# The key mask of 64-wide self attention: added by VectorE with the row maximum in place of TensorE matmuls

## The edit

The mask matmuls go, and each score matmul starts its own half of the bank. VectorE takes, for each of the two query tiles of a head, one `tensor_tensor_reduce`: it adds the mask row to the scores, scales the sum by -1, writes it to the SBUF tile of the probabilities and reduces it by minimum to the negated row maximum. ScalarE takes the exponential of that tile in place, with a scale of -1. The score banks are free once the maxima are taken, so TensorE waits for `maxed` where it waited for `exped`, and the wait of ScalarE for the tile of probabilities moves to VectorE. Cross attention is as before.

```diff
--- before.py
+++ after.py
@@ -1055,20 +1055,15 @@
             def score(k, p):
                 b, g, _ = place(k, 2 * p)
                 if k:
-                    pe.wait_ge(exped, 4 * (k - 1) + 2 * p + 2)
+                    pe.wait_ge(maxed if masked else exped, 4 * (k - 1) + 2 * p + 2)
                 else:
                     pe.wait_ge(tfree, 2 * nu if p else nu)
-                if masked:
-                    for u in range(2):
-                        r = slice(u * DH, (u + 1) * DH)
-                        pe.matmul(scores[2 * p + u][:, :].rearrange("p (t k) -> p t k", t=QT), c.lead[r, :], c.m_key[r, b:b + 1, :].to_broadcast([DH, QT, S]),
-                                  start=True, stop=False)
                 for t in range(QT):
                     for u in range(2):
                         r = slice(u * DH, (u + 1) * DH)
                         mm = pe.matmul(scores[2 * p + u][:, t * S:(t + 1) * S],
                                        c.qT[r, g, (b * QT + t) * P:(b * QT + t + 1) * P], c.kT[r, g, b * S:(b + 1) * S],
-                                       start=not masked, stop=(t == QT - 1 or not masked))
+                                       start=True, stop=True)
                         if t == QT - 1:
                             mm.then_inc(scored, 1)
 
@@ -1180,6 +1175,15 @@
                 dve.wait_ge(exped, 4 * k + s + 1)
                 dve.reciprocal(c.pair_inv[:, k % 2, s, :], c.pair_sum[:, k % 2, s, :]).then_inc(inverted, 1)
 
+            def mask_and_max(k, s):
+                b, _, _ = place(k, s)
+                if k >= 2:
+                    dve.wait_ge(turned, 4 * (k - 2) + s + 1)
+                for t in range(QT):
+                    least = dve.tensor_tensor_reduce(probs(k, s)[:, t, :], scores[s][:, t * S:(t + 1) * S], c.m_key[:, b, :],
+                                                     -1.0, -LOWEST, ALU.add, ALU.min, c.pair_nmx[:, k % 2, s, t:t + 1])
+                least.then_inc(maxed, 1)
+
             def copy(k, s):
                 dve.wait_ge(turned, 4 * k + s + 1)
                 if s == 0 and k:
@@ -1222,8 +1226,11 @@
                 if i < n:
                     for s in range(4):
                         dve.wait_ge(scored, 4 * i + s + 1)
-                        dve.tensor_reduce(c.pair_nmx[:, i % 2, s, :], scores[s][:, :].rearrange("p (t k) -> p t k", t=QT),
-                                          AX.X, ALU.max, negate=True).then_inc(maxed, 1)
+                        if masked:
+                            mask_and_max(i, s)
+                        else:
+                            dve.tensor_reduce(c.pair_nmx[:, i % 2, s, :], scores[s][:, :].rearrange("p (t k) -> p t k", t=QT),
+                                              AX.X, ALU.max, negate=True).then_inc(maxed, 1)
                         if i == 1 and s % 2:
                             value_out(4 if s == 1 else 6)
                         if i == 0 and s == 1:
@@ -1295,11 +1302,12 @@
                 if i < n:
                     for s in range(4):
                         act.wait_ge(maxed, 4 * i + s + 1)
-                        if i >= 2:
+                        if i >= 2 and not masked:
                             act.wait_ge(turned, 4 * (i - 2) + s + 1)
                         for t in range(QT):
-                            ex = act.activation(probs(i, s)[:, t, :], scores[s][:, t * S:(t + 1) * S], ACT.Exp,
-                                                bias=c.pair_nmx[:, i % 2, s, t:t + 1],
+                            p = probs(i, s)[:, t, :]
+                            ex = act.activation(p, p if masked else scores[s][:, t * S:(t + 1) * S], ACT.Exp,
+                                                bias=c.pair_nmx[:, i % 2, s, t:t + 1], scale=-1.0 if masked else 1.0,
                                                 accum_out=c.pair_sum[:, i % 2, s, t:t + 1])
                         ex.then_inc(exped, 1)
                         if i == 1 and s % 2:
```

## The computation

```python
sim = jnp.einsum('bhid,bhjd->bhij', q, k)
if mask is not None:
    sim = jnp.where(mask[:, None, None, :], sim, -jnp.finfo(sim.dtype).max)
attn = jax.nn.softmax(sim, axis=-1)
out = jnp.einsum('bhij,bhjd->bhid', attn, v)
...
for l in range(L):
    x = attention(h, h, Wq[l], Wk[l], Wv[l], Wo[l], bo[l], pe_q, pe_q, mask) + x
    x = attention(h, chunked_seq, cWq[l], cWk[l], cWv[l], cWo[l], cbo[l], pe_q, pe_k, None) + x
```

## Baseline

| what | value |
|---|---|
| time, median of 3 runs | 1367.29 us (1366.02 to 1367.43) |
| the profiled execution's own time | 1366.68 us |
| its span in the trace | 1364.8 us |
| TensorE matmul busy | 1206.1 us, 88% |
| TensorE weight load busy | 790.5 us, 58% |
| VectorE busy | 882.2 us, 65% |
| ScalarE busy | 699.4 us, 51% |
| GpSimd busy | 300.3 us, 22% |
| row maxima of the 64-wide stages (L1225) | 256 instructions of VectorE, 160.1 us |
| mask matmuls (L1064) | 128 matmuls of TensorE, median 386 ns each |

### Profiler output for the unedited kernel

One profiled execution on the slowest core, in us unless ns is written; L12 is line 12 of the kernel. 1 busy time (PEld: TensorE's weight loads), 2 busy tenths in 40 slices (PEclk: granted clock), 3 DMA queues, 4 the chain that ended last, 5 costly groups with the idle time before them and its releaser, 6 DMA issues. The chain is left out here.

```text
span 1364.8 us, 23803 instructions
## 1 busy us (share of the span) xinstructions
PE 1206.1 (88%) x8298; PEld 790.5 (58%) x8314; DVE 882.2 (65%) x2703; ACT 699.4 (51%) x1937; POOL 300.3 (22%) x600
## 2 busy tenths in 40 slices
PE   1888788989999989989989989989999878897895
PEld 0354566755766756756746756746657644344584
DVE  2568546677767667677577678487677466567531
ACT  0466332327737547647448558458467235653232
POOL 2300000002604403405204405205216000001335
PEclk9998888999999999999989999999999988999997
DMA  5200000020010020010020010100000050001043
GB/s 153 84 1 1 1 0 1 1 78 3 1 63 1 1 79 1 1 63 1 12 69 1 1 63 1 60 21 1 1 1 1 3 160 1 1 1 36 17 112 30
DMA packets 41554, 38.65 MB, mean 28 GB/s; under 512 B 3561, under 2 KB 34847, under 8 KB 41436
## 3 DMA queue, kind: packets, MB, share of 16 engines
q1 hardware_dynamic: 31708, 31.44, 7.3%
q0 software_dynamic: 3280, 2.44, 1.2%
q10 hardware_dynamic: 6448, 3.24, 0.9%
HBM read 34.15 MB, written 3.96 MB: 28 GB/s over the span
## 5 line engine op out<-in xcount | busy, mean ns | idle before, releaser
L1256 POOL TENSOR_SCALAR probsT<-probsT,pair_inv 128x256 f32<-128x256 f32 x256 | 117.5, 484 | 695.3 <-DVE pair_inv L1181 695.3
L1225 DVE TENSOR_REDUCE pair_neg_max<-bank 128x2 f32<-128x512 f32 x256 | 160.1, 682 | 40.7 <-PE bank L1069 40.7
L1187 DVE COPY probsT<-bank 128x512 f32<-128x512 f32 x192 | 127.5, 677 | 57.9 <-PE bank L1089 57.9
L1301 ACT ACTIVATE roped<-bank,pair_neg_max 128x256 f32<-128x256 f32 x256 | 117.8, 486 | 36.4 <-DVE pair_neg_max L1225 36.4
L1301 ACT ACTIVATE probsT<-bank,pair_neg_max 128x256 f32<-128x256 f32 x256 | 117.7, 485 | 35.6 <-DVE pair_neg_max L1225 35.5
L1256 POOL TENSOR_SCALAR roped<-roped,pair_inv 128x256 f32<-128x256 f32 x256 | 117.3, 485 | 79.7 <-DVE pair_inv L1181 79.7
L1069 PE MATMUL bank<-kT,qT 64*128 64x256 f32 x1024 | 130.7, 383 | 0.0
L1104 PE MATMUL bank<-probsT,v_tok 128*64 128x256 f32 x1024 | 124.6, 385 | 0.0
L1069 PEld LDWEIGHTS bank<-kT,qT 64*128 64x128 f32 x1024 | 95.5, 187 | 23.2 <-issue 6.9
L1136 PE MATMUL bank<-w_attn,xT 128*128 128x512 f32 x192 | 97.2, 635 | 13.1 <-PEq L1485 6.1
L961 DVE TENSOR_REDUCE neg_max_heads<-bank 128x2 f32<-128x512 f32 x128 | 79.5, 683 | 34.7 <-PE bank L885 33.9
(11 more groups left out here) (353 smaller groups left out, 2254.7 us busy)
## 6 DMA issues: line engine op xcount, KB each, us to landing
w_attn<-in_L_xattn_Wq SPq DMA_DIRECT2D x4, 512.0 KB, 4.0
w_attn<-in_L_xattn_Wk SPq DMA_DIRECT2D x4, 512.0 KB, 5.0
w_attn<-in_L_xattn_Wv SPq DMA_DIRECT2D x4, 512.0 KB, 6.3
w_attn<-in_L_xattn_Wo SPq DMA_DIRECT2D x4, 512.0 KB, 7.2
ew<-in_L_xattn_ff_w SPq DMA_DIRECT2D x8, 256.0 KB, 2.9
w_attn<-in_L_xattn_cWq SPq DMA_DIRECT2D x4, 512.0 KB, 3.5
w_attn<-in_L_xattn_cWk SPq DMA_DIRECT2D x4, 512.0 KB, 4.9
w_attn<-in_L_xattn_cWv SPq DMA_DIRECT2D x4, 512.0 KB, 6.3
```

What stands on the lines that cost most here:

```text
L1187: dve.tensor_copy(c.probsT[:, s, :], turn_bank(4 * k + s)[:, :]).then_inc(copied, 1)
L1225: dve.tensor_reduce(c.pair_nmx[:, i % 2, s, :], scores[s][:, :].rearrange("p (t k) -> p t k", t=QT), AX.X, ALU.max, negate=True).then_inc( ...
L1256: done = pool.tensor_scalar(p, p, c.pair_inv[:, k % 2, s, t:t + 1], 1.0, ALU.mult, ALU.mult)
L1301: ex = act.activation(probs(i, s)[:, t, :], scores[s][:, t * S:(t + 1) * S], ACT.Exp, bias=c.pair_nmx[:, i % 2, s, t:t + 1], accum_out=c.p ...
```

## Measured

The kernel now needs 0.54% less time.

The changed kernel takes 1357.97 us (median of eight runs, 1355.89 to 1363.02), the kernel before 1366.08 us in eight runs beside it: ratio 0.9946, 95% interval 0.993 to 0.9961, so 5 to 10 us less. The profiled execution of the changed kernel took 1360.46 us and spans 1358.6 us, 6.2 us less than the span before.

A forecast was written before the change was run, and what follows sets the result against it. TensorE was taken to set the pace of masked iterations; 0.24 to 0.34 us gained in each of 32 made 7.7 to 10.9 us, less a little at stage ends: 1359.5 us, 8 times in 10 between 1355.5 and 1366.

The forecast's parts named there:

- four mask matmuls: TensorE, steady masked iteration: removing them cuts 6.23 us to the unmasked 5.89 us, 0.34 us less, if nothing else limits.
- VectorE would have room: VectorE, masked iteration: eight fused instructions take 2.9 to 3.0 us, just about using up 0.47 us idle before first copy.
- up to 0.1 us of lateness: First copy of transposed probabilities: lateness beyond VectorE's idle time lengthens each iteration, leaving 0.24 to 0.34 us gained.
- 32 iterations: Four masked stages of eight iterations, all counted as gaining: 7.7 to 10.9 us in all.
- Earlier scores: TensorE, masked stages: score banks come free after the maximum, not the exponential; pays only in first iterations, no size given.
- The ends of the stages: Ends of masked stages: a little less gain, as ScalarE and not TensorE ends the chain; no size given.
- The other side: VectorE beside busy GpSimd: fused instructions every 0.45 us, iterations some 0.35 us longer, kernel about 1378 us; chance of slower 0.13.

## Review

### Why the prediction was right, and where its sum was off

**What made the kernel faster.** In the steady part of a masked stage TensorE runs without a gap (busy 37.27 of 37.28 us before, 34.99 of 35.00 us after), and its four mask matmuls take 0.34 us of each iteration: 6.23 us with them, 5.89 us without. That is the cause of the gain, and it was forecast so. With the matmuls taken out and nothing else changed an iteration took 5.89 us; with them put back beside the new VectorE work it took 6.23 us. Both hold whichever way VectorE takes its maximum.

**That VectorE would have room.** The forecast: eight fused instructions at 0.36 to 0.38 us, so VectorE reaches the first copy of transposed probabilities 0.4 to 0.6 us later and uses up its 0.47 us of idle time there, with up to 0.1 us of lateness. Measured: one every 0.345 us, 2.77 us to the reciprocals that follow, and 0.25 us of idle time left. The fused instruction was sized a little too large, and one help was overlooked. VectorE in a stage without mask, in the changed kernel's trace:

```profile
445.29 2.48 DVE L1232 TENSOR_REDUCE pair_neg_max<-bank 128x2 f32<-128x512 f32 x4 [0.55 <-PE bank L1064]
447.69 0.46 DVE L1176 RECIPROCAL pair_inv<-pair_sum 128x2 f32<-128x2 f32 x2
448.62 0.69 DVE L1191 COPY probsT<-bank 128x512 f32<-128x512 f32 x1 [0.48 <-PE bank L1084]
```

The reciprocals start 2.40 us after the first maximum here and 2.77 us after it in a masked stage, but the pair of them ahead of the copy takes 0.46 us here, with a gap between the two until ScalarE's row sums of the second head are there, and 0.33 us without a gap in a masked stage. So VectorE gets to the copy 0.37 - 0.13 = 0.24 us later. No iteration beyond the first two became longer than TensorE's 5.89 us.

**The step that was mis-sized: 32 iterations.** The sum took all eight iterations of four stages at TensorE's pace, 7.7 to 10.9 us. Only six of eight run at it: the gain there is 2.02 us a stage (37.29 to 35.27 us), 8.1 us in all. In the first two the chain goes through VectorE and ScalarE: reciprocals wait for exponentials, maxima follow the reciprocals, copies of the values lie between, and VectorE is busy without a break from its last wait to the end of iteration 1. There the mask matmuls hid behind other work (taking them out alone shortened these two iterations from 15.77 to 15.64 us), and the longer VectorE and ScalarE work does not: with the change they take 16.24 us. That gives back 0.47 us a stage, 1.9 us in all, and leaves 6.2 us. Of the 0.47 us, 0.36 us lie in VectorE's unbroken stretch (4.19 us from the first maximum of iteration 1 to the first copy, 3.83 us before) and 0.11 us ahead of it, where VectorE waits for ScalarE's exponentials; that these would be slower (one every 0.50 us instead of 0.45 us) was not in the sum. With mask matmuls, plain maxima and plain exponentials kept in the first two iterations these took 15.77 us again, and the other six 5.89 us each.

**Earlier scores.** The forecast said that scores might start earlier in the first iterations, since their banks come free after the maximum. They do, by 0.26 us in iteration 1, and it pays nothing: with TensorE's wait put back to the exponential a masked stage took 64.86 us, the same as with the change.

**The ends of the stages.** A small loss was forecast at the ends, where ScalarE and not TensorE was to end the chain. There is none: 13.35 us from the start of the first output projection to the end of the last, before and after. The loss lies at the start.

**The other side.** The forecast's strongest case against itself was a fused instruction slowed to one every 0.45 us beside the busy GpSimd, and a slower kernel. It wasn't slowed: of the eight fused instructions of an iteration the first three start while GpSimd still normalizes the iteration before (from 542.05 to 545.70 us in one of them), the rest after it has finished, and all are 0.34 to 0.35 us apart; GpSimd's eight instructions take 3.65 us as against 3.67 us before. The Trainium skill, "SBUF — State Buffer", section "Who interferes with whom", states that a VectorE instruction with at most one SBUF input, outside the two-port modes, doesn't contend with GpSimd; here only the mask row comes from SBUF, the scores from PSUM, and the trace agrees.

The measured 1357.97 us against the forecast 1359.5 us is closer than the sum deserves. Two errors partly cancelled: the forecast allowed for up to 0.1 us of lateness in each of 32 iterations, which didn't come, and it left out that eight of the 32 gain nothing of the kind and lose 1.9 us. Besides, the traced stages account for 6.2 us (66.41 to 64.86 us in four masked stages), the medians differ by 8.1 us, and the interval of the ratio holds both.

### What to carry to other kernels

Before a gain per iteration is multiplied by the number of iterations, look in the trace at how many of them run at the pace of the engine that is relieved: the first ones of a short pipeline may hang on another engine, and the work moved there lengthens them. When work moves to an engine, the idle time ahead of its next item that another engine waits for (here 0.47 us ahead of one copy, of which 0.24 us were used) says what it can take; the busy share of the engine (65%) doesn't. To tell a removal from what replaces it, run the removal alone and the replacement alone.

### What the runs showed of the hardware

The fused instruction comes as two in the trace, and the second overlaps the fused instruction that follows. VectorE's timeline of the changed kernel:

```profile
539.03 0.42 DVE L1183 CUSTOM_DVE_ANT_0 roped<-bank,m_key 128x256 f32<-128x256 f32 x1 [0.26 <-PE bank L1064]
539.38 0.08 DVE L1183 DVE_READ_ACCUMULATOR2_ANT pair_neg_max<- 128x1 f32 x1
539.38 0.42 DVE L1183 CUSTOM_DVE_ANT_0 roped<-bank,m_key 128x256 f32<-128x256 f32 x1
539.73 0.08 DVE L1183 DVE_READ_ACCUMULATOR2_ANT pair_neg_max<- 128x1 f32 x1
```

The read of the accumulator starts together with the next fused instruction, and the two together advance by 0.345 us; what the read costs of that is not shown, as no run leaves it out. In the 128-wide attention of this kernel, where the sum goes back to PSUM, the instruction lasted 0.43 to 0.47 us and the next started after 0.36 us; written to SBUF it lasts 0.42 us at steps of 0.345 us.

ScalarE's exponential got slower when it read SBUF in place, with a scale of -1, and not PSUM with a scale of 1; no run tells the two apart. The kernel before, and then the changed kernel:

```profile
542.66 0.47 ACT L1301 ACTIVATE roped<-bank,pair_neg_max 128x256 f32<-128x256 f32 x1 [1.32 <-DVE pair_neg_max L1225]
...
544.93 0.49 ACT L1301 ACTIVATE roped<-bank,pair_neg_max 128x256 f32<-128x256 f32 x1
```

```profile
545.74 0.51 ACT L1309 ACTIVATE probsT<-probsT,pair_neg_max 128x256 f32<-128x256 f32 x1 [0.90 <-DVE pair_neg_max L1183]
...
546.24 0.49 ACT L1309 ACTIVATE probsT<-probsT,pair_neg_max 128x256 f32<-128x256 f32 x1
```

In the changed kernel they start 0.50 us apart; in the kernel before, reading PSUM, one started every 0.45 us ((544.93 - 542.66) / 5). The Trainium skill, "Perfetto Trace Analysis", section "Optimizing Scalar/DVE Operations", gives ScalarE about 93 ns of overhead per instruction on SBUF and about 51 ns on PSUM; that difference of 42 ns agrees with the step of 0.04 to 0.05 us here. In the steady part that is hidden; in the first two iterations, where VectorE waits for ScalarE, it is part of the price: against a kernel without mask matmuls and without the fused form, 0.23 us of 0.60 us a stage arise in that part.
